# A new order of the stages in a fused vision tower, GpSimd's tensor instructions kept apart from VectorE's two-operand ones

## What was changed

Only the text of ORDER is new. The same stages stand in it, each once, in another sequence; no instruction, tile, size or wait rule in the code is changed. As bank choice and semaphore counts are worked out from the list, they follow it. Three places of the diff, the first group's mixes, the end of the third group's FFN, and the last group:

```diff
-za1.0 za0.0 z1.0 z0.0 ez1.0 idb.0 ez0.0 h0.0 h1.0 eh0.0 d0.0 x0.0 za0.1 eh1.0 d1.0 x1.0 xa.0 xb.0 exa.0 mwk1.0 exb.0 cen.0 mrv1.0 z0.1 emw1.0 emk1.0
-pmw1.0 emr1.0 pmk1.0 emv1.0 mrv0.0 ez0.1 pmr1.0 mwk0.0 emr0.0 emv0.0 pmr0.0 mgg.0 emw0.0 emk0.0 pmw0.0 r.0 emg1.0 pmk0.0 emg0.0 w1.0 er.0 ws.0 pmv1.0
-k.0 ew1.0 pmg0.0 w2.0 ek.0 pmv0.0 za1.1 ew2.0 pmg1.0 sp.0 ed.0 g0.0 kda.0 wp.0 eg0.0 v1.0 kdb.0 a0.0 ev1.0 g1.0 kdc.0 v0.0 eg1.0 kdd.0 a1.0 ev0.0 wq.0
+za1.0 za0.0 z1.0 z0.0 ez1.0 ez0.0 h1.0 h0.0 eh1.0 d1.0 x1.0 za0.1 eh0.0 d0.0 x0.0 xa.0 xb.0 exa.0 cen.0 mwk1.0 exb.0 mwk0.0 emw1.0 z0.1 emk0.0 pmw1.0
+emw0.0 emk1.0 pmw0.0 mrv1.0 pmk0.0 w1.0 emv1.0 pmk1.0 idb.0 mrv0.0 emr1.0 ew1.0 pmr1.0 mgg.0 emr0.0 pmr0.0 w2.0 emg0.0 emv0.0 k.0 pmg0.0 ew2.0 emg1.0
+ws.0 pmg1.0 r.0 pmv1.0 g0.0 er.0 pmv0.0 ek.0 ed.0 za1.1 ez0.1 sp.0 kda.0 wp.0 z1.1 kdb.0 a0.0 ez1.1 v0.0 kdc.0 a1.0 ev0.0 g1.0 kdd.0 wq.0 a2.0 eg1.0
...
-silu5.2 conv6.2 t1.3 c7.2 t0.3 ab4.2 conv7.2 et0.3 et1.3 yg0.3 silu6.2 yg1.3 silu7.2 big4.2 ab5.2 y0.3 ab6.2 big5.2 big6.2 ab7.2 y1.3 fin1.1 big7.2
-l0.3 fin0.1 mx.2 lr0.3 fs.2 emx.2 sc2.2 l1.3 s2.2 es2.2 nb0.3 lr1.3 ys0.2 ys1.2 yr0.2 ys2.2 yr1.2 fa0.2 ys3.2 yr2.2 fa1.2 ys4.2 yr3.2 fa2.2 ys5.2
+big2.2 t0.3 ab3.2 g1.3 conv6.2 eg0.3 et0.3 et1.3 yg0.3 tu7.2 eg1.3 big3.2 yh.3 ab4.2 yg1.3 c7.2 big4.2 y0.3 silu6.2 conv7.2 ab5.2 ab6.2 big5.2 y1.3
+silu7.2 big6.2 ab7.2 big7.2 l0.3 mx.2 emx.2 lr0.3 sc2.2 l1.3 s2.2 fs.2 es2.2 lr1.3 ys0.2 ys1.2 yr0.2 ys2.2 yr1.2 fa0.2 ys3.2 yr2.2 fa1.2 ys4.2 yr3.2
...
-big3.3 tu7.3 silu4.3 conv5.3 ab4.3 c6.3 big4.3 silu5.3 conv6.3 c7.3 ab5.3 conv7.3 silu6.3 ab6.3 big5.3 silu7.3 big6.3 ab7.3 fin0.2 big7.3 fin1.2 mx.3
-fs.3 emx.3 sc2.3 s2.3 es2.3 ys0.3 ys1.3 yr0.3 ys2.3 yr1.3 fa0.3 ys3.3 yr2.3 fa1.3 ys4.3 yr3.3 fa2.3 ys5.3 yr4.3 fa3.3 ys6.3 yr5.3 fa4.3 ys7.3 yr6.3
+ab1.3 ab2.3 big1.3 silu4.3 big2.3 ab3.3 c6.3 big3.3 ab4.3 conv6.3 silu5.3 c7.3 big4.3 silu6.3 conv7.3 ab5.3 ab6.3 big5.3 silu7.3 big6.3 ab7.3 big7.3
+nd1.2 mx.3 fin1.2 emx.3 sc2.3 s2.3 fs.3 es2.3 fin0.2 ys0.3 ys1.3 yr0.3 ys2.3 yr1.3 fa0.3 ys3.3 yr2.3 fa1.3 ys4.3 yr3.3 fa2.3 ys5.3 yr4.3 fa3.3 ys6.3
```

More of the change, by code:

```diff
@@ L46 @@
 ORDER = """
-za1.0 za0.0 z1.0 z0.0 ez1.0 idb.0 ez0.0 h0.0 h1.0 eh0.0 d0.0 x0.0 za0.1 eh1.0 d1.0 x1.0 xa.0 xb.0 exa.0 mwk1.0 exb.0 cen.0 mrv1.0 z0.1 emw1.0 emk1.0
-pmw1.0 emr1.0 pmk1.0 emv1.0 mrv0.0 ez0.1 pmr1.0 mwk0.0 emr0.0 emv0.0 pmr0.0 mgg.0 emw0.0 emk0.0 pmw0.0 r.0 emg1.0 pmk0.0 emg0.0 w1.0 er.0 ws.0 pmv1.0
-k.0 ew1.0 pmg0.0 w2.0 ek.0 pmv0.0 za1.1 ew2.0 pmg1.0 sp.0 ed.0 g0.0 kda.0 wp.0 eg0.0 v1.0 kdb.0 a0.0 ev1.0 g1.0 kdc.0 v0.0 eg1.0 kdd.0 a1.0 ev0.0 wq.0
-a2.0 a3.0 z1.1 ea.0 at.0 ez1.1 eat.0 h1.1 sb.0 h0.1 eh1.1 sa.0 d1.1 o0.0 eh0.1 x1.1 d0.1 o1.0 eo0.0 x0.1 ov0.0 xa.1 eo1.0 pw0.0 ov1.0 cp.0 exa.1 pw1.0
@@ L51 @@
[L51 to L70, removed]
@@ L71 @@
-eu4.2 tu0.2 nd1.1 kdc.3 tu1.2 c0.2 v0.3 eu5.2 c1.2 conv0.2 tu2.2 ev0.3 a0.3 kdd.3 silu0.2 a1.3 ab0.2 a2.3 conv1.2 c2.2 u6.2 a3.3 eu6.2 conv2.2 silu1.2
-tu3.2 ea.3 u7.2 c3.2 nd0.1 at.3 eu7.2 conv3.2 mgg.3 eat.3 sb.3 tu4.2 sa.3 tu5.2 tu6.2 emg0.3 ab1.2 o1.3 silu2.2 emg1.3 pmg0.3 c4.2 big1.2 pmg1.3 o0.3
-conv4.2 eo1.3 silu3.2 ab2.2 ov1.3 g1.3 eo0.3 big2.2 pw1.3 ab3.2 ov0.3 c5.2 g0.3 big3.2 eg1.3 pw0.3 n1.3 silu4.2 conv5.2 yh.3 eg0.3 c6.2 tu7.2 n0.3
-silu5.2 conv6.2 t1.3 c7.2 t0.3 ab4.2 conv7.2 et0.3 et1.3 yg0.3 silu6.2 yg1.3 silu7.2 big4.2 ab5.2 y0.3 ab6.2 big5.2 big6.2 ab7.2 y1.3 fin1.1 big7.2
@@ L75 @@
-l0.3 fin0.1 mx.2 lr0.3 fs.2 emx.2 sc2.2 l1.3 s2.2 es2.2 nb0.3 lr1.3 ys0.2 ys1.2 yr0.2 ys2.2 yr1.2 fa0.2 ys3.2 yr2.2 fa1.2 ys4.2 yr3.2 fa2.2 ys5.2
-yr4.2 fa3.2 ys6.2 yr5.2 fa4.2 ys7.2 yr6.2 fa5.2 nb1.3 yr7.2 fa6.2 fa7.2 ef0.2 ef1.2 ln0.3 ln1.3 am0.3 am1.3 xq0.3 bs1.2 xq1.3 qt0.3 eqt0.3 bs0.2 qt1.3
-rr1.2 eqt1.3 u0.3 u1.3 eu0.3 nd1.2 rr0.2 u2.3 eu1.3 u3.3 nd0.2 eu2.3 u4.3 eu3.3 u5.3 eu4.3 tu0.3 eu5.3 tu1.3 c0.3 u6.3 c1.3 conv0.3 eu6.3 u7.3 conv1.3
-silu0.3 tu2.3 ab0.3 c2.3 tu3.3 silu1.3 conv2.3 c3.3 ab1.3 conv3.3 eu7.3 silu2.3 tu4.3 big1.3 ab2.3 tu5.3 c4.3 tu6.3 big2.3 silu3.3 conv4.3 ab3.3 c5.3
@@ L79 @@
-big3.3 tu7.3 silu4.3 conv5.3 ab4.3 c6.3 big4.3 silu5.3 conv6.3 c7.3 ab5.3 conv7.3 silu6.3 ab6.3 big5.3 silu7.3 big6.3 ab7.3 fin0.2 big7.3 fin1.2 mx.3
-fs.3 emx.3 sc2.3 s2.3 es2.3 ys0.3 ys1.3 yr0.3 ys2.3 yr1.3 fa0.3 ys3.3 yr2.3 fa1.3 ys4.3 yr3.3 fa2.3 ys5.3 yr4.3 fa3.3 ys6.3 yr5.3 fa4.3 ys7.3 yr6.3
-fa5.3 yr7.3 fa6.3 fa7.3 ef1.3 bs1.3 ef0.3 rr1.3 nd1.3 bs0.3 fin1.3 rr0.3 nd0.3 fin0.3
+za1.0 za0.0 z1.0 z0.0 ez1.0 ez0.0 h1.0 h0.0 eh1.0 d1.0 x1.0 za0.1 eh0.0 d0.0 x0.0 xa.0 xb.0 exa.0 cen.0 mwk1.0 exb.0 mwk0.0 emw1.0 z0.1 emk0.0 pmw1.0
@@ new lines @@
+emw0.0 emk1.0 pmw0.0 mrv1.0 pmk0.0 w1.0 emv1.0 pmk1.0 idb.0 mrv0.0 emr1.0 ew1.0 pmr1.0 mgg.0 emr0.0 pmr0.0 w2.0 emg0.0 emv0.0 k.0 pmg0.0 ew2.0 emg1.0
+ws.0 pmg1.0 r.0 pmv1.0 g0.0 er.0 pmv0.0 ek.0 ed.0 za1.1 ez0.1 sp.0 kda.0 wp.0 z1.1 kdb.0 a0.0 ez1.1 v0.0 kdc.0 a1.0 ev0.0 g1.0 kdd.0 wq.0 a2.0 eg1.0
+h0.1 a3.0 v1.0 ea.0 eh0.1 at.0 ev1.0 h1.1 eat.0 sb.0 sa.0 cp.0 eh1.1 d0.1 o0.0 eg0.0 d1.1 cs.0 x0.1 o1.0 x1.1 eo0.0 ov0.0 pw0.0 xa.1 eo1.0 ov1.0 n0.0
+pw1.0 yh.0 exa.1 mwk0.1 n1.0 emw0.1 t1.0 emk0.1 t0.0 et1.0 xb.1 pmk0.1 et0.0 yg1.0 mwk1.1 yg0.0 exb.1 pmw0.1 y0.0 emk1.1 emw1.1 pmk1.1 mgg.1 l0.0
@@ new lines @@
+pmw1.1 y1.0 emg1.1 lr0.0 emg0.1 pmg1.1 mrv1.1 nb0.0 l1.0 pmg0.1 ln0.0 k.1 emr1.1 lr1.0 am0.0 w1.1 ek.1 pmr1.1 emv1.1 mrv0.1 ew1.1 xq0.0 w2.1 nb1.0
+emr0.1 ln1.0 emv0.1 pmr0.1 qt0.0 g0.1 eqt0.0 ew2.1 am1.0 u0.0 pmv0.1 r.1 xq1.0 pmv1.1 g1.1 er.1 eu0.0 sp.1 ed.1 qt1.0 u1.0 kda.1 eqt1.0 v0.1 eu1.0
+u2.0 kdb.1 v1.1 eu2.0 eg1.1 u3.0 kdc.1 a0.1 eu3.0 u4.0 ev1.1 a1.1 ev0.1 u5.0 kdd.1 tu0.0 eu4.0 a2.1 c0.0 tu1.0 eu5.0 conv0.0 a3.1 c1.0 tu2.0 ea.1
+conv1.0 u6.0 silu0.0 at.1 eu6.0 za1.2 eat.1 silu1.0 sa.1 c2.0 sb.1 conv2.0 u7.0 tu3.0 z1.2 c3.0 ab0.0 conv3.0 ab1.0 eu7.0 big1.0 silu2.0 o1.1 silu3.0
@@ new lines @@
+ab2.0 ab3.0 big2.0 tu4.0 eo1.1 o0.1 big3.0 c4.0 ov1.1 ez1.2 conv4.0 pw1.1 tu5.0 eo0.1 za0.2 c5.0 ov0.1 silu4.0 conv5.0 pw0.1 eg0.1 ab4.0 n1.1 tu6.0
+yh.1 n0.1 c6.0 big4.0 silu5.0 tu7.0 conv6.0 t1.1 c7.0 t0.1 z0.2 et0.1 et1.1 yg0.1 silu6.0 yg1.1 ab5.0 conv7.0 y0.1 ab6.0 ez0.2 big5.0 silu7.0 big6.0
+h1.2 ab7.0 big7.0 l0.1 mx.0 eh1.2 h0.2 emx.0 lr0.1 sc2.0 d1.2 s2.0 eh0.2 x1.2 fs.0 es2.0 d0.2 y1.1 x0.2 ys0.0 xa.2 ys1.0 yr0.0 ys2.0 yr1.0 ys3.0 fa0.0
+exa.2 ys4.0 fa1.0 yr2.0 ys5.0 mwk0.2 yr3.0 ys6.0 yr4.0 fa2.0 emk0.2 yr5.0 fa3.0 nb0.1 yr6.0 l1.1 pmk0.2 mwk1.2 fa4.0 lr1.1 emk1.2 fa5.0 emw1.2 fa6.0
@@ new lines @@
+ys7.0 mrv0.2 emw0.2 pmw1.2 yr7.0 emv0.2 fa7.0 pmw0.2 emr0.2 mrv1.2 nb1.1 ef0.0 pmk1.2 xb.2 emr1.2 ln0.1 pmr0.2 ef1.0 w1.2 bs1.0 ln1.1 pmr1.2 k.2 exb.2
+am1.1 ew1.2 am0.1 mgg.2 ek.2 xq1.1 w2.2 pmv0.2 emv1.2 xq0.1 emg1.2 r.2 ew2.2 pmv1.2 emg0.2 pmg0.2 qt0.1 v1.2 eqt0.1 er.2 pmg1.2 ed.2 u0.1 sp.2 qt1.1
+eu0.1 u1.1 g1.2 eu1.1 rr1.0 eqt1.1 kda.2 u2.1 u3.1 eu2.1 v0.2 eu3.1 kdb.2 eg1.2 u4.1 tu0.1 eu4.1 u5.1 nd1.0 kdc.2 a0.2 fin1.0 g0.2 c0.1 eu5.1 kdd.2
+u6.1 ev1.2 a1.2 eu6.1 conv0.1 tu1.1 eg0.2 a2.2 c1.1 a3.2 silu0.1 conv1.1 tu2.1 ea.2 u7.1 ev0.2 tu3.1 eu7.1 at.2 c2.1 za0.3 eat.2 sb.2 sa.2 conv2.1
@@ new lines @@
+ab0.1 tu4.1 silu1.1 o0.2 bs0.0 ab1.1 c3.1 big1.1 tu5.1 silu2.1 rr0.0 conv3.1 o1.2 ab2.1 eo0.2 c4.1 ov0.2 tu6.1 silu3.1 pw0.2 conv4.1 za1.3 eo1.2
+silu4.1 nd0.0 ov1.2 c5.1 n0.2 pw1.2 fin0.0 tu7.1 conv5.1 z0.3 ab3.1 c6.1 n1.2 big2.1 silu5.1 c7.1 big3.1 t0.2 conv6.1 ab4.1 t1.2 z1.3 et0.2 et1.2
+big4.1 yg0.2 silu6.1 ab5.1 yg1.2 yh.2 ab6.1 conv7.1 ez1.3 y1.2 ez0.3 big5.1 silu7.1 big6.1 ab7.1 h0.3 big7.1 l1.2 mx.1 eh0.3 lr1.2 h1.3 emx.1 sc2.1
+d0.3 s2.1 eh1.3 x0.3 y0.2 es2.1 d1.3 ys0.1 x1.3 yr0.1 fs.1 ys1.1 xa.3 nb1.2 yr1.1 ys2.1 ys3.1 yr2.1 fa0.1 ys4.1 exa.3 fa1.1 l0.2 yr3.1 mwk1.3 yr4.1
@@ new lines @@
+ys5.1 fa2.1 lr0.2 emw1.3 yr5.1 fa3.1 ys6.1 mwk0.3 nb0.2 yr6.1 ys7.1 fa4.1 emw0.3 pmw1.3 yr7.1 fa5.1 emk1.3 fa6.1 pmw0.3 emk0.3 fa7.1 mrv1.3 ef0.1
+pmk0.3 ef1.1 ln0.2 w1.3 pmk1.3 emr1.3 ew1.3 mrv0.3 am0.2 ln1.2 w2.3 am1.2 xq0.2 ew2.3 pmr1.3 emv1.3 qt0.2 k.3 emr0.3 pmv1.3 bs0.1 ed.3 xb.3 ek.3
+pmr0.3 bs1.1 xq1.2 rr0.1 emv0.3 eqt0.2 r.3 rr1.1 nd0.1 pmv0.3 qt1.2 er.3 u0.2 exb.3 u1.2 sp.3 v1.3 eqt1.2 eu0.2 kda.3 eu1.2 u2.2 fin0.1 u3.2 u4.2
+eu2.2 kdb.3 eu3.2 u5.2 a0.3 eu4.2 tu0.2 v0.3 c0.2 kdc.3 eu5.2 ev1.3 tu1.2 ev0.3 u6.2 kdd.3 a1.3 eu6.2 a2.3 c1.2 nd1.1 conv0.2 a3.3 fin1.1 tu2.2 ea.3
@@ new lines @@
+conv1.2 silu0.2 at.3 tu3.2 mgg.3 eat.3 c2.2 sa.3 u7.2 sb.3 emg0.3 conv2.2 silu1.2 o1.3 c3.2 emg1.3 eu7.2 conv3.2 pmg1.3 silu2.2 tu4.2 eo1.3 o0.3
+pmg0.3 c4.2 ov1.3 silu3.2 conv4.2 pw1.3 tu5.2 eo0.3 g0.3 ab0.2 ov0.3 c5.2 n1.3 pw0.3 ab1.2 conv5.2 tu6.2 silu4.2 ab2.2 n0.3 silu5.2 big1.2 c6.2 t1.3
+big2.2 t0.3 ab3.2 g1.3 conv6.2 eg0.3 et0.3 et1.3 yg0.3 tu7.2 eg1.3 big3.2 yh.3 ab4.2 yg1.3 c7.2 big4.2 y0.3 silu6.2 conv7.2 ab5.2 ab6.2 big5.2 y1.3
+silu7.2 big6.2 ab7.2 big7.2 l0.3 mx.2 emx.2 lr0.3 sc2.2 l1.3 s2.2 fs.2 es2.2 lr1.3 ys0.2 ys1.2 yr0.2 ys2.2 yr1.2 fa0.2 ys3.2 yr2.2 fa1.2 ys4.2 yr3.2
@@ new lines @@
```

(6 more changed lines are left out.)

## What the kernel has to compute

```python
h = silu(patches @ W1 + b1) @ W2 + b2                         # (128, 16, 256)
# attention: four heads of a linear recurrence over 16 steps
delta = shifted - x
xp = tanh((x + delta * mu_x) @ Wx1.T)                         # five low-rank parts
mus = einsum('blnr,hnr->blnh', xp, Wx2) + x_bias              # mu_r, mu_w, mu_k, mu_v, mu_g
r = (x + delta * mu_r) @ Wr.T; k, v, g alike
w = -exp(tanh((x + delta * mu_w) @ Ww1.T) @ Ww2.T + bw2)
o_t = r_t . (S + bonus * k_t v_t);  S = exp(w_t) * S + k_t v_t
o = headnorm(o) * ln_w + ln_b
attn = (o * silu(g)) @ Wo.T
h = layernorm(h + attn)
# FFN: 8 bit activations, ternary weights
u = depthwise_conv3(bit_linear(h, w1));  y = bit_linear(silu(u), w2)
h = layernorm(h + y)
```

## Baseline

| | |
|---|---|
| time, median of 3 runs | 312.19 us (311.67 to 312.2) |
| profiled execution | 310.0 us, its span 307.9 us |
| TensorE busy | 261.3 us (85%), 1262 matmuls |
| VectorE busy | 237.1 us (77%) |
| ScalarE busy | 194.6 us (63%) |
| GpSimd busy | 78.4 us (25%), 72 instructions |
| GpSimd, forty adds of the mixes | 51.2 us, 1302 ns each |
| mean granted clock of TensorE | 0.939 |

### One profiled run, no edit

One profiled execution on the slowest core, in us unless ns is written; L12 is line 12 of the kernel. 1 busy time (PEld: TensorE's weight loads), 2 busy tenths in 40 slices (PEclk: granted clock), 3 DMA queues, 4 the chain that ended last, 5 costly groups with the idle time before them and its releaser, 6 DMA issues.

```text
span 307.9 us, 4123 instructions
## 1 busy us (share of the span) xinstructions
PE 261.3 (85%) x1262; PEld 149.2 (48%) x1262; DVE 237.1 (77%) x472; ACT 194.6 (63%) x331; POOL 78.4 (25%) x72
## 2 busy tenths in 40 slices
PE   3989999999999999998999999999999565744470
PEld 1433346475653754663455656644547444323250
DVE  0015799979697399899997898999989996479564
ACT  1022063532386998573988996548799866899562
POOL 1000870037713022008701320187007110100001
PEclk9999999999999999999999999999999998775565
DMA  7588003200000001500010000000000010000101
GB/s 216 176 297 365 0 2 102 89 16 0 1 2 0 2 0 14 192 2 0 1 68 2 0 3 0 2 0 2 0 2 1 0 71 0 0 0 0 69 2 68
DMA packets 5093, 13.61 MB, mean 44 GB/s; under 512 B 720, under 2 KB 2000, under 8 KB 4688
## 3 DMA queue, kind: packets, MB, share of 16 engines
q1 hardware_dynamic: 3776, 12.06, 11.2%
q10 hardware_dynamic: 1296, 1.29, 1.3%
HBM read 11.25 MB, written 2.10 MB: 43 GB/s over the span
## 4 chain that ended last, share of the span: by engine, by line
PE 48%; DVE 21%; issue 16%; ACT 7%; POOL 5%; DMA 1%; ACTq 0%; POOLq 0%; DVEq 0%
PE bank L363 14%; PE bank L376 10%; PE bank L523 4%; PE bank L552 4%; PE bank L583 3%; POOL mix L1099 3%; DVE mix L874 2%; PE bank L451 2%; PE bank L491 2%; DVE cv L1021 2%; POOL ostd L1109 2%; PE bank L399 2%; ACT cv L770 2%; PE bank L561 1%; DMA tokw_sb<-in_tokw 1%
## 5 line engine op out<-in xcount | busy, mean ns | idle before, releaser
L1099 POOL TENSOR_TENSOR mix<-mix,h 128x512 f32<-128x512 f32 x40 | 51.2, 1302 | 78.1 <-DVE mix L874 78.1
L376 PE MATMUL bank<-xT,tokw_sb 128*128 128x512 f32 x96 | 46.0, 628 | 5.1 <-DMA tokw_sb<-in_tokw 5.1
L1116 POOL TENSOR_TENSOR rs<-mv,cst 128x2 f32<-128x2 f32 x16 | 12.6, 787 | 103.6 <-DVE mv L975 103.1
L1021 DVE SCALAR_TENSOR_TENSOR cv<-bank,col,cv 128x480 f32<-128x480 f32 x32 | 22.8, 713 | 13.2 <-ACT cv L770 13.2
L874 DVE SCALAR_TENSOR_TENSOR mix<-bank,col,delta 128x512 f32<-128x512 f32 x40 | 28.2, 743 | 5.2 <-PE bank L363 5.2
L376 PEld LDWEIGHTS bank<-xT,tokw_sb 128*128 128x128 f32 x96 | 18.6, 201 | 27.5 <-issue 20.5
L363 PE MATMUL bank<-mix,attw_sb 128*128 128x512 f32 x64 | 30.1, 601 | 0.2 <-POOL mix L1099 0.2
L770 ACT ACTIVATE cv<-bank,col 128x512 f32<-128x512 f32 x32 | 24.5, 775 | 2.3 <-PE bank L561 1.2
L1109 POOL TENSOR_TENSOR ostd<-ovar,cst 128x8 f32<-128x8 f32 x8 | 13.9, 1736 | 43.5 <-DVE ovar L952 43.3
L561 PE MATMUL bank<-cst,ut 128*128 128x128 f32 x128 | 20.0, 296 | 4.6 <-ACT ut L625 2.5
L1024 DVE SCALAR_TENSOR_TENSOR cv<-bank,col,cv 128x480 f32<-128x480 f32 x32 | 23.0, 718 | 1.1
(11 more groups left out here) (123 smaller groups left out, 475.3 us busy)
## 6 DMA issues: line engine op xcount, KB each, us to landing
xT<-in_x SPq DMA_DIRECT2D x6, 768.0 KB, 4.3
y<-in_ffw SPq DMA_DIRECT2D x2, 1024.0 KB, 9.2
out_dram<-res SPq DMA_DIRECT2D x8, 256.0 KB, 2.1
xT<-in_x SPq DMA_DIRECT2D x6, 256.0 KB, 6.1
attw_sb<-in_attw SPq DMA_DIRECT2D x1, 1088.0 KB, 6.5
...
```

The costliest lines, as they stand in the source:

```text
L376: last = nc.tensor.matmul(ps(f"z{j}", it)[:, 0:c], tokw_sb[:, t, j * P:(j + 1) * P], xT[:, t, 0:c], start=(t == 0), stop=(t == KT - 1))
L1021: nc.vector.scalar_tensor_tensor(out=c3[:, :, 1:L], in0=u3[:, :, 0:L - 1], scalar=col[:, c:c + 1], in1=c3[:, :, 1:L], op0=ALU.mult, op1=AL ...
L1099: nc.gpsimd.tensor_tensor(mix[:, n, 0:c], mix[:, n, 0:c], h0s[it % 2][:, j, 0:c], ALU.add).then_inc(made(f"pm{name}{j}", it)[0], 1)
```

## On the chip

New time over old: 1.0223, so slower.

| | before | after |
|---|---|---|
| median | 312.09 us (311.67 to 312.2, 4 runs) | 319.22 us (317.66 to 319.73, 4 runs) |
| profiled execution, its span | 310.0, 307.9 us | 319.67, 317.6 us |
| mean granted clock | 0.939 | 0.914 |
| TensorE busy | 261.3 us | 269.6 us, the same 1262 matmuls |
| VectorE busy | 237.1 us | 235.3 us |

The ratio is 1.0223, with a 95% interval of 1.0183 to 1.0262: the new order is slower by about 7.1 us. The two profiled executions differ by 9.7 us, because the one of before is faster than its median (310.0 against 312.09 us); sums of the loss go by medians, and the places are read from the traces.

What follows compares the result with a forecast made beforehand. The prediction took TensorE as the bound from 30 to 240 us, then a chain through VectorE and ScalarE to the end. Its sum was 312.2 - 0.3 - 0.7 + 0.3 = 311.5 us, range 308.6 to 314.4.

Steps and rivals of the forecast that it cites:

- Only waits and collisions can change: Whole kernel: every stage computes what it did, so an order can win only the 5.8 us of TensorE gaps from 30 to 240 us.
- no gain, no loss: First group: w and k come first for both halves, GpSimd's adds still run one after another, TensorE as full as now.
- The clock: TensorE between 30 and 240 us: 204.18 us of matmuls in 210 us, taken at full clock.
- The strongest way to the other side: Holding adds and products apart delays a projection or the maxima: 2 us of new TensorE gaps, about 314 us; slower 0.34.
- The collisions: GpSimd adds and VectorE instructions: about 2 us lost on each, nearly all under a busy TensorE; 0.3 us gained on the path.
- The gates of the last group: End of kernel: gates up to 1.4 us earlier, maxima ending about 0.5 us after the output products; 0.7 us taken off.
- keep their order and length: Last group's steps: unchanged, but one result norm of about 1 us moves behind the scale's eviction; 0.3 us charged.

## Afterwards

### Why the prediction was wrong

It forecast 311.5 us in a range of 308.6 to 314.4, with 0.46 on faster, and the kernel took 319.22 us.

**Main cause.** The new list makes TensorE wait 3.09 us at 59 to 62 us for a PSUM bank: the second half of the first group's value product is given the bank that the weight means hold until VectorE has rounded the FFN's weights, and after that wait the granted clock is 0.50 for about 3.5 us. With the weight means in another bank and the list as it is the kernel took 314.35 us, 4.9 us less. With the order of before in that first part alone it took 314.02 us, and with the new order in the first part alone 317.75 us. With the wait kept and TensorE given products of zeros during it, the clock stayed at 1.00 and the kernel took 316.34 us. In the traces 1.8 us are the half clock and 3.6 hang on the wait; by the medians it is 2.9 and 2.0.

**Behind the rest, 2 us,** is a second fall of the clock, 0.53 on average from 235 to 246 us, behind an idle stretch of 1.4 us ahead of the last group's weighted sums. With the bank changed and that stretch filled by six products of zeros the clock stayed at 1.00 there and the kernel took 310.44 us, 0.45% less than before timed beside it (interval 0.17 to 0.73%); with the bank alone it was 0.67% more (0.3 to 1.03%). So closing this place gave about 3.5 us back.

**A third place** shows in the traces only: in the last group the new order took 2.0 us longer (last step below), also with the other two places closed. With the two places closed the median is no longer above that of before, so they are what makes the new order slower. That it gains elsewhere is not shown: with both closed the fastest run took 309.79 us, and the fastest of the kernel of before 309.69.

Step by step:

- "Only waits and collisions can change": true, but the prediction then looked for waits in the data flow alone. Banks are handed out by the list; the diff moved `v1.0` (the second half of the first group's values) behind `wq.0` (the rounding of the FFN's weights), and reading off the bank would have shown a wait for the end of a chain of six VectorE instructions of 1.2 to 1.3 us each. This is the step that failed: such waits were put at nothing, and this one cost 4.9 us with the half clock behind it.
- The first group, "no gain, no loss": wrong by 5 us. It looked at the mixes, and they did come out as said, since the first adds start at 31.0 us (31.2 before) and TensorE doesn't wait for them there. The wait came at 59 us, at the values.
- The clock was counted as 1.00 for the whole of the body. The strongest way to the other side was sized as 2 us of new gaps, one for one. Measured: 3.1 us of idle cost 4.9, and filling 1.4 us of idle gave about 3.5 back. The profile of before shows the clock falling in its last part, where TensorE has pauses; the prediction could have read that there and priced a gap by its length only. The Trainium skill (TensorE: Matmul & The Clock Gate, section Part 1: The HAM clock gate) says that the engine's clock is gated by how busy it has been, 1.2 GHz when idle and 2.4 GHz when busy; the traces agree on both levels, 0.50 and 1.00, and on idle time as what comes before each of these two falls.
- The collisions are worth little, 0.3 us on the path: the traces fit this, though no run took them by themselves. VectorE's busy time fell by 1.8 us and the forty adds stayed at 51.1 us (51.2). TensorE's products waited 0.2 us in all for the adds before and nothing after; for the slow gate of the first group they waited 0.41 us before and 0.51 after, where one gate still takes 1.75 us. The Trainium skill (GPSIMD Engine Reference, section 1. Specifications) says that GpSimd shares its SBUF interfaces with VectorE and contends with VectorE instructions that have two SBUF inputs; the trace agrees, with the longest of the instructions that take the running maximum of the FFN's sizes, which have two such inputs, down from 1328 to 693 ns once the order had changed. It was rare: the mean of the 28 went from 732 to 688 ns.
- The gates of the last group up to 1.4 us earlier, and the maxima about 0.5 us late behind the output products: right as a mechanism. TensorE's wait ahead of the output products fell from 2.95 to 0.54 us. In the kernel with both places closed they start at 243.40 us against 244.85, which holds what was won or lost ahead of them too, and the maxima's transposes wait 0.39 us behind them.
- The last group's steps "keep their order and length", with 0.3 us charged for a result norm: too small. From the transposes of the third group's maxima to those of the last group took 39.10 us before and 41.10 after, 39.13 with the order of before in all but the first part, and 39.52 to 41.39 in the six other kernels with the new order there (41.20 with both places closed). In the traces of before and after the up products of the last group start 1.3 us later behind the third group's transposes (17.30 against 16.00 us), after down products that took 6.3 us instead of 5.3 with the clock lower there, and the other 0.7 us come behind them. How much of it is the order and how much the clock was not run by itself.
